# Attention stacks of a mixed layer kernel filled with zeros from 75 to 128 rows

## What was changed

Rows 72 to 124 of both stacks become zeros, and the three rows of maxima and of ones move to rows 125 to 127 (`KM` = 125). `max_scores` contracts over 125 rows and `scores` over all 128. `qst` rows 72 to 124 are written by DMAs from a tile of zeros in pieces of 16, 32 and 5 partitions, `kst` rows 72 to 95 in pieces of 16 and 8, and rows 96 to 127 of the columns of `kst` by one memset of GpSimd near the kernel's start. The DMAs go in three parts: heads 0 to 3, heads 4 to 7, and heads 8 to 31, the last behind the loads of stack 2, which is released when all have landed.

```diff
--- before.py
+++ after.py
@@ -77,7 +77,7 @@
     NP = 3
     ND = NP * HD
     KD = NP * ND
-    KS = KD + NP
+    KM = P - NP
     PARTS = (NP, 2 * NP - 1)
     WRITES = tuple(-(-n // NP) for n in PARTS)
     F = k1.shape[0]
@@ -206,8 +206,8 @@
         mT = sb("mT", [NP * HG * TB, 2, P], BF16)
         rc = sb("rc", [P, TB, HG])
 
-        untouched = (BLOCKS[1] - BODY) // TILES[1]
-        assert untouched * I2 >= HG * L // 2 and untouched * M >= HG * L // 2
+        untouched = -(-HG * L // (2 * min(I2, M)))
+        assert untouched * TILES[1] <= BLOCKS[1] - BODY
 
         def beside_pairs(s):
 
@@ -234,7 +234,7 @@
         s_idf = sem("s_idf")
         s_x = [sem(f"s_x{q}") for q in range(B)]
         s_w, s_wx, s_wo, s_we, s_wa = sem("s_w"), sem("s_wx"), sem("s_wo"), sem("s_we"), sem("s_wa")
-        s_one = sem("s_one")
+        s_one, s_below = sem("s_one"), sem("s_below")
         s_idb, s_const, s_decay = sem("s_idb"), sem("s_const"), sem("s_decay")
         s_st, s_rstd, s_v, s_p, s_xn = sem("s_st"), sem("s_rstd"), sem("s_v"), sem("s_p"), sem("s_xn")
         s_tr, s_trs = sem("s_tr"), sem("s_trs")
@@ -253,7 +253,7 @@
         s_qk, s_qks, s_part = sem("s_qk"), sem("s_qks"), sem("s_part")
         s_pw = [sem(f"s_pw{o}") for o in range(2)]
         s_stk = [sem(f"s_stk{r}") for r in range(2 * GB)]
-        s_ones, s_one_rows, s_vv, s_vvs = sem("s_ones"), sem("s_one_rows"), sem("s_vv"), sem("s_vvs")
+        s_blank, s_ones, s_one_rows, s_vv, s_vvs = sem("s_blank"), sem("s_ones"), sem("s_one_rows"), sem("s_vv"), sem("s_vvs")
         stack_ready = sem("stack_ready")
         s1_ready, s1_free, split_done = sem("s1_ready"), sem("s1_free"), sem("split_done")
         mT_ready, mT_copied, max_in = sem("mT_ready"), sem("mT_copied"), sem("max_in")
@@ -284,6 +284,12 @@
                     c = o * a
                     sp.dma_start(stack[ND * a:ND * a + ND, hd:hd + HG, :].rearrange("p h n -> p (h n)"),
                                  scr[o][b, c:c + NP, :, HG * g:HG * g + HG].rearrange("c d h n -> (c d) (h n)")).then_inc(s_stk[i % (2 * GB)], 16)
+
+        def blank_rows(sp, h0, h1):
+
+            for stack, r0, r1 in ((qst, KD, KD + 16), (qst, KD + 16, KD + 48), (qst, KD + 48, KM), (kst, KD, KD + 16), (kst, KD + 16, KI)):
+                sp.dma_start(stack[r0:r1, h0:h1, :].rearrange("p h n -> p (h n)").rearrange("p (a n) -> p a n", n=8 * M),
+                             zeros[0:r1 - r0].bitcast(BF16).unsqueeze(1).broadcast_to([r1 - r0, (h1 - h0) * L // (8 * M), 8 * M])).then_inc(s_blank, 16)
 
         def stacked(sp, i):
             sp.wait_ge(s_stk[i % (2 * GB)], 16 * 2 * NP * (i // (2 * GB) + 1))
@@ -358,6 +364,8 @@
             with sp.Fori(0, BODIES[1] - 1) as j:
                 q = sp.snap(j * 4)
                 quads(q + 4, q + QUADS[0], xq[1], oq[1], q)
+            sp.wait_ge(d_ready, NT + (BLOCKS[0] + untouched * TILES[1]) // 2)
+            blank_rows(sp, 0, HG)
             write_parts(sp, 0)
             for r in range(4):
                 sp.wait_ge(acc_done, (QUADS[0] + QUADS[1] - 4) * 2 + (2 * r + 4))
@@ -365,18 +373,21 @@
                 if r == 0:
                     sp.wait_ge(d_ready, NT + NPAIR - BODY // 2)
                     load_stack(sp, 0)
+            sp.wait_ge(s_blank, 16 * 5)
             stacked(sp, 0)
             sp.wait_ge(d_ready, NT + NPAIR)
             sp.wait_ge(s_one_rows, 16)
             for b in range(2):
-                sp.dma_start(qst[KD:KS, HEADS * b:HEADS * b + HEADS].rearrange("p h n -> p (h n)"), one_rows).then_inc(s_ones, 16)
+                sp.dma_start(qst[KM:P, HEADS * b:HEADS * b + HEADS].rearrange("p h n -> p (h n)"), one_rows).then_inc(s_ones, 16)
+            blank_rows(sp, HG, 2 * HG)
             load_stack(sp, 1)
+            sp.wait_ge(s_blank, 16 * 10)
             stacked(sp, 1)
             sp.wait_ge(s_ones, 32)
             for i in range(NGR):
                 sp.wait_ge(mT_copied, i + 1)
                 hd = HG * (i % (2 * GB))
-                sp.dma_start(kst[KD:KS, hd:hd + HG, :].rearrange("p h n -> p (h n)"), mT[:, i % 2, :]).then_inc(max_in, 16)
+                sp.dma_start(kst[KM:P, hd:hd + HG, :].rearrange("p h n -> p (h n)"), mT[:, i % 2, :]).then_inc(max_in, 16)
                 sp.wait_ge(max_in, 16 * (i + 1))
                 for n in LOADS.get(i, ()):
                     if n % GB == 0:
@@ -384,6 +395,9 @@
                     if n >= 2 * GB:
                         sp.wait_ge(s2_ready, HG * TB * (n - 2 * GB + 1))
                     load_stack(sp, n)
+                    if n == 2:
+                        blank_rows(sp, 2 * HG, SH)
+                        sp.wait_ge(s_blank, 16 * 15)
                     if n == i + 2:
                         stacked(sp, n)
                 if i + 2 < NGR and i + 2 not in LOADS.get(i, ()):
@@ -440,6 +454,8 @@
             own(pool.affine_select(out=before[:], in_=before[:], pattern=[[1, GROUPS], [-1, GROUPS]], compare_op=ALU.is_ge,
                                    fill=0.0, base=-1, channel_multiplier=0))
             pool.sem_inc(s_const, 1)
+            own(pool.memset(arena[KI:P, E * I2:E * I2 + half], 0.0))
+            pool.sem_inc(s_below, 1)
 
             for q in range(B, 2 * B):
                 rstd_of(q)
@@ -1376,7 +1392,7 @@
 
                 if c % 2 == 0:
                     pe.wait_ge(s1_free, 2 * HG * i + (2 * h + c // 2 + 1))
-                ins = pe.matmul(ps[:, c, :], flat(kst[0:KD, head(i, h), P * c:P * c + P]), flat(qst[0:KD, head(i, h), :]),
+                ins = pe.matmul(ps[:, c, :], flat(kst[0:KM, head(i, h), P * c:P * c + P]), flat(qst[0:KM, head(i, h), :]),
                                 start=True, stop=True)
                 if c % 2:
                     ins.then_inc(s1_ready, 1)
@@ -1386,7 +1402,7 @@
                 if mt == 0 and h == 0:
                     pe.wait_ge(max_in, 16 * i + 16)
                 pe.wait_ge(exp_ready, HG * TB * i + (HG * mt + h + 1))
-                pe.matmul(ps[:, 4 + h % 2, :], flat(qst[0:KS, head(i, h), P * mt:P * mt + P]), flat(kst[0:KS, head(i, h), :]),
+                pe.matmul(ps[:, 4 + h % 2, :], flat(qst[:, head(i, h), P * mt:P * mt + P]), flat(kst[:, head(i, h), :]),
                           start=True, stop=True).then_inc(s2_ready, 1)
 
             def values(i, k, mt):
@@ -1467,6 +1483,7 @@
                     elif what == "v":
                         pe.wait_ge(s_vvs, b + 1)
 
+            pe.wait_ge(s_below, 1)
             pe.wait_ge(stack_ready, 1)
             for h in range(HG):
                 for c in range(TB):
```

## What the kernel has to compute

```python
q = _split_heads(x @ Wq.T + bq)     # 16 heads of 8
k = _split_heads(x @ Wk.T + bk)
v = _split_heads(x @ Wv.T + bv)
scores = jnp.einsum('hbnd,hbmd->hbnm', k, q) * SCALE
attn = jax.nn.softmax(scores, axis=-1)
out = jnp.einsum('hbnm,hbmd->hbnd', attn, v)
```

## The kernel as it stood

| | |
|---|---|
| time, median of 3 runs | 751.99 us (751.57 to 756.26) |
| the profiled execution | 760.05 us, span 758.3 us |
| mean granted TensorE clock | 0.865 of full speed |
| TensorE matmuls, busy | 585.9 us (77%) |
| VectorE, ScalarE, GpSimd, busy | 498.3, 365.9, 377.3 us |

### One profiled run, no edit

The page is one execution under the profiler, slowest core; times in us unless marked ns, Lnnn a source line. Parts: engine busy times, 40 slices in busy tenths (PEclk is TensorE's granted clock), DMA queues, the critical chain, the costliest instruction groups (busy, mean ns, idle before and its releaser), DMA issues.

```text
span 758.3 us, 12444 instructions
## 1 busy us (share of the span) xinstructions
PE 585.9 (77%) x3460; PEld 350.2 (46%) x3471; DVE 498.3 (66%) x1138; ACT 365.9 (48%) x826; POOL 377.3 (50%) x406
## 2 busy tenths in 40 slices
PE   4922940009999999999876969889999998759983
PEld 2422630009899999988731223223223332424552
DVE  4597881005565566778768678668957883397875
ACT  3200410005666666666522637557756777446531
POOL 6022577775656626563548787478444000134552
PEclk9975875558999999999965889889979999968998
DMA  6999731135777767776752243216104200000000
GB/s 199 387 355 255 291 98 48 52 97 164 211 200 205 202 175 208 203 199 184 206 128 73 68 122 92 54 34 179 34 1 120 64 1 1 1 0 1 15 15 29
DMA packets 102273, 94.23 MB, mean 124 GB/s; under 512 B 11420, under 2 KB 87292, under 8 KB 102012
## 3 DMA queue, kind: packets, MB, share of 16 engines
q1 hardware_dynamic: 94042, 76.96, 34.1%
q0 software_dynamic: 8192, 16.79, 7.7%
HBM read 46.02 MB, written 47.24 MB: 123 GB/s over the span
## 4 chain that ended last, share of the span: by engine, by line
PE 50%; DVE 16%; DMA 11%; POOL 11%; issue 10%; ACT 1%; SPq 1%; POOLq 0%; DVEq 0%; ACTq 0%
PE ps L1277 9%; PE ps L1293 7%; PE ps L1389 7%; POOL xd L456 7%; PE ps L1399 6%; PE ps L1379 5%; DVE mx L1010 4%; DMA xd<-xt,idx 4%; PE ps L1272 4%; PE ps L1285 3%; PE ps L1530 3%; DMA big<-od,idx 2%; POOL big L471 2%; DVE st L722 2%; DMA scr<-places 2%
## 5 line engine op out<-in xcount | busy, mean ns | idle before, releaser
L1010 DVE TENSOR_REDUCE mx<-ps 128x2 f32<-128x1024 f32 x128 | 151.3, 1218 | 54.9 <-PE ps L1379 54.4
L640 ACT ACTIVATE big<-ps 128x512 f32<-128x512 f32 x256 | 140.7, 596 | 70.6 <-PE ps L1389 68.2
L456 POOL DMA_INDIRECT xd<-xt,idx x128 | 128.8, 1006 | 86.9 <-issue 58.7
L471 POOL DMA_INDIRECT big<-od,idx x80 | 77.1, 964 | 60.7 <-issue 23.8
L924 DVE COPY xbT<-ps 128x256 f32<-128x256 f32 x128 | 53.9, 421 | 76.7 <-PE ps L1272 74.3
L583 ACT ACTIVATE sg<-ps 128x176 f32<-128x176 f32 x128 | 40.6, 317 | 130.5 <-PE ps L1277 130.5
L1272 PE MATMUL ps<-idf,big 128*128 128x128 f32 x256 | 50.8, 280 | 66.6 <-DMA big<-xd 61.6
L1277 PE MATMUL ps<-arena,xbT 128*128 x512 | 99.8, 318 | 1.1 <-DVE xbT L924 0.9
L1389 PE MATMUL ps<-arena 75*128 75x512 bf16 (+1 forms) x256 | 91.1, 412 | 9.6 <-ACT big L640 6.0
L1379 PE MATMUL ps<-arena 72*128 72x512 bf16 (+1 forms) x256 | 78.3, 422 | 19.8 <-DVE mx L1010 18.3
L413 POOL TENSOR_SCALAR rstd<-mv 128x4 f32<-128x4 f32 x20 | 6.0, 299 | 151.5 <-DVE mv L725 151.5
(11 more groups left out here) (211 smaller groups left out, 886.9 us busy)
## 6 DMA issues: line engine op xcount, KB each, us to landing
xd<-zeros SPq DMA_DIRECT2D x2, 8192.0 KB, 44.5
big<-xd SPq DMA_DIRECT2D x64, 256.0 KB, 3.2
od<-big SPq DMA_DIRECT2D x64, 256.0 KB
arena<-scr SPq DMA_DIRECT2D x96, 96.0 KB
arena<-w_gu SPq DMA_DIRECT2D x1, 5632.0 KB
scr<-places SPq DMA_DIRECT2D x8, 384.0 KB, 3.2
arena<-w_d SPq DMA_DIRECT2D x1, 2816.0 KB
xd<-xt,idx POOLq DMA_INDIRECT x128, 2.2
```

What stands on the lines that cost most here:

```text
L456: pool.indirect_dma_start(out=xd[f], out_offset=bass.IndirectOffsetOnAxis(ap=idx[:, t, k:k + 1], axis=0), in_=xt[:, t], in_offset=None).th ...
L471: pool.indirect_dma_start(out=slot[:, k], out_offset=None, in_=od[f], in_offset=bass.IndirectOffsetOnAxis(ap=idx[:, t, k:k + 1], axis=0)). ...
L640: act.activation(ering[:, HG * (mt % 2) + h], ps[:, 4 + h % 2, :], ACT.Exp, scale=SCALE).then_inc(exp_ready, 1)
L1010: v.tensor_reduce(mx[:, k, TB * h + 2 * a:TB * h + 2 * a + 2], ps[:, 2 * a:2 * a + 2, :], AX_X, ALU.max).then_inc(s1_free, 1)
```

## Forecast, written ahead of the run

The prediction took TensorE to bound most of the attention stage. Two thirds to three quarters of 28 us at low clock would save 9 to 11 us, against 1 us charged for zeros: 742 us, range 730 to 757.

## Timing with the edit

Change in run time: +1.0%.

The changed kernel takes 760.60 us (median of 42 runs, 756.01 to 763.80), the kernel before 753.57 us in the same comparison (42 runs, 747.04 to 762.28). The ratio is 1.0101, with a 95% interval of 1.0085 to 1.0117: about 7 us slower. The ratios leave out executions that took over 1.5% more than the fastest of their kernel, the medians do not, and the profiled execution of before, at 760.05 us, is one of those left out, so a low clock in its trace may be that execution's and not the kernel's. The forecast was 742 us, faster by over 1%, with a range of 730 to 757.

A forecast was written before the change was run, and what follows sets the result against it.

The forecast's parts named there:

- Filled matmuls take no extra time each: Attention-stage matmuls on TensorE: they stream the same 512 columns, so no extra time each and nothing saved in the instructions.
- A busy engine that stays at the low level: TensorE, busy all 5.00 us at 0.50 in 415 to 420 us: filled matmuls should bring the full clock sooner.
- Two thirds to three quarters of 28 us at the low clock: TensorE on the path: about 10 us before 425, 3 near 445, 5 near 490, nearly 10 near 550; saves 9 to 11.
- 1.9 MB take about 10 us: Zeros for 24 heads, 77 rows of 1 KB, before stack 2's release: priced from 8 MB in 44.5 us, ending near 411.
- charged 1 us for the last part: Cost of the third part of zeros: end near 411 us, first group wants stack 2 at about 413; 1 us charged.
- The way to the other side: 16- and 32-partition pieces at half rate, stack 2 near 421 us, no clock gain: about 760 us; slower by over 1% 0.15.
- Nothing was charged for the first two parts: Zero writes for heads 0 to 3 and 4 to 7: the prediction called these two parts small and gave no time.
- The memset by GpSimd fits in that engine's idle time: GpSimd at the kernel's start: the memset was to fit in its idle time; no cost was given.

## Looking back

### Why the prediction was wrong

The main cause: the last part of the zero writes, 1.9 MB for heads 8 to 31, held stack 2 back, and TensorE stood 11.6 us in front of its first full group. With that part written by ScalarE in its idle time and nothing else of substance changed the kernel takes 748.12 us, 0.63% below the kernel before (interval 0.29% to 0.98%), where the changed kernel is 1.01% above it. In the two profiles the changed kernel is 2.1 us ahead of the other before the stand, 13.0 behind after it and 15.0 behind at the last group of the attention stage.

- "Filled matmuls take no extra time each": right. Four `max_scores` take 1.03 us at the full clock and 1.91 us at the low one, with 125 rows as with 72. Over the whole kernel, at mixed clocks, one took 421 ns on average after and 422 before, and the `scores`, of which 235 of 256 are in the profile after, 396 and 412.
- "A busy engine that stays at the low level suggests that matmuls on 72 and 75 rows count for little; filled ones bring the full clock back sooner": borne out in most of the profiles, not in all. After a stand of over 11 us, filled matmuls had the full clock after 3.7 to 4.4 us in three kernels and 75-row ones after over 6 us in one. From the `max_scores` that lead into the first groups of `scores`, it took 7.0 to 8.5 us in four kernels with filled rows and over 20 in the two with 72 and 75 rows that had no stand. In a fifth kernel with filled rows, the one with the last part of the zeros cut in three, it took 13.6 us, and why is open. The Trainium skill, page "TensorE: Matmul & The Clock Gate", section "Part 1: The HAM clock gate", says that "the default state is throttled, and activity releases the throttle"; the traces agree: the clock was at 0.50 through the stand and at 1.00 from 428 us, with TensorE at work again since 424.12. How soon it came differed here between full rows and 72 or 75 of them, with everything else of substance the same.
- "Two thirds to three quarters of 28 us at the low clock run at twice the clock, so 9 to 11 us are saved": the size is right, partly by luck. The two pairs of kernels that differ in the filling alone or nearly so give 8 and 11 us. But the 28 us held 5 near 490 us and nearly 10 near 550 from one profile of the kernel before. Another kernel with 75 rows, with only the first two parts of the zeros, had 0.79 and 1.00 in these stretches, where the profile had 0.50 and 0.76. What filling gave lies earlier: the full clock 14 us sooner, at about 410 instead of 424 us.
- "1.9 MB take about 10 us", worked out from 8 MB cleared in 44.5 us: this is the step that failed. It took 22.3 us, from the first issue to the release of the stack. Already the 44.5 us was misread: it is the middle of two clearings, one of which landed after 24.9 us and the other after 64.2. The faster one would have given some 6 us, so the reading does not explain the miss; the kind of row does. The clearing writes DRAM from 128 partitions; these pieces write 5 to 32 partitions of SBUF, and moved near 100 GB/s at 16 and 200 at 32. The forecast charged 1 us for the last part, and by the kernels with and without it the last part costs 12 us with filled rows and 15 with 75.
- The way to the other side, "pieces move at half that rate, TensorE stands for 8 us", was the right mechanism, and its time of 760 us came true by luck, as two errors cancel: the stand was 11.6 us and not 8, and the clock did gain.
- Nothing was charged for the first two parts. Their issues hold the SyncE queue for 3.78 and 3.56 us ahead of the writing of the q and k parts and of the loads of stack 1. The kernel with these two parts and unfilled matmuls is at 1.0041 of before, with an interval of 0.9987 to 1.0094, so nothing to 7 us; this stays open.
- "The memset by GpSimd fits in that engine's idle time": in step with the profile, where its busy time in 20 to 30 us goes from 0.00 to 3.79 us while TensorE's stays at 9.92.

By ratios: +0.4% for the first parts, -1.0% for the filling, +1.6% for the last part. These are the steps from one measured kernel to the next, so they add up to the +1.0% by construction and do not test it. A kernel with the last part left out altogether was not tried, as its rows would hold the bits of expert weights; the one with ScalarE's copies stands for it, and it also sends the ones later. Only reading from DRAM and a piece of 48 were tried on the DMA itself; the stand stayed at 12.3 and 11.1 us.

### What to carry to other kernels

Price a DMA by a row with the same partitions on the same side of memory, not by bytes over the rate of a large one: here 16 written partitions gave 100 GB/s, 32 gave 200, and 48 in one row 155. When slow writes stand in the way on a queue, cutting them up moves the wait to the next thing on it (2.3 us became 7.4 us for 12 KB); an engine that idles at that time can write the same zeros without holding anything up (11.45 us of ScalarE). Where TensorE is busy and yet at 1.2 GHz, try how many rows its matmuls use, and not only the gaps. And before counting low-clock stretches of one profile as time to be won, see whether a second profile has them.

### What the runs showed of the hardware

- TensorE was busy 5.00 of 5.00 us in 415 to 420 us at a granted clock of 0.50 with 72- and 75-row matmuls and the float32 ones between them; the clock was full 20.3 and 20.5 us after the `max_scores` before them had begun, in the two kernels with these rows and no stand. With 125 and 128 rows it was full after 7.0 to 8.5 us in four kernels and after 13.6 in a fifth.
- After a stand of over 11 us the full clock came 3.7, 4.4 and 4.4 us after the restart in three kernels with filled rows, and after over 6 us in the one with 75.
- Five DMA pieces of 5 to 32 partitions with 24 KB on each partition took some 20 us together; by their rates one of 16 and one of 32 took about 4 us each, and one of 48 as long as these two. Reading from DRAM instead of SBUF changed neither rate.
- 12 KB landed 7.44 us after their issue behind such pieces on the same queue, and after 2.27 us without them.
